# Router logits computed with the tokens as the stationary operand

**Trace summary.** How to read it: one execution, slowest core, us unless ns; L and a number is a source line. 1 busy time by engine, 2 the same in 40 slices (tenths; PEclk the granted TensorE clock), 3 DMA queues, 4 the chain that set the end, 5 groups by cost and what they waited for, 6 DMA issues and landing times.

```text
span 885.5 us, 14668 instructions
## 1 busy us (share of the span) xinstructions
PE 835.6 (94%) x5262; PEld 728.2 (82%) x5262; DVE 590.9 (67%) x1284; ACT 387.7 (44%) x717; POOL 329.8 (37%) x251
## 2 busy tenths in 40 slices
PE   8788999999999999999998999999999999999990
PEld 7464775877868868588677899999999999999990
DVE  4675778778778787878878476565656657565340
ACT  5435337344263453633534345353544445453330
POOL 4840303033021330212235803818375472814333
PEclk9997899999999999999999999999999999999995
DMA  6631131411414014131032422334434332421111
GB/s 225 163 96 40 34 97 36 120 32 28 111 37 119 12 38 118 36 74 35 24 120 90 132 87 77 68 106 95 113 83 85 102 81 67 101 64 20 18 19 19
DMA packets 93985, 66.94 MB, mean 76 GB/s; under 512 B 55110, under 2 KB 80892, under 8 KB 93928
## 3 DMA queue, kind: packets, MB, share of 16 engines
q1 hardware_dynamic: 40312, 55.40, 21.9%
q0 software_dynamic: 53088, 10.30, 8.5%
q10 hardware_dynamic: 528, 0.52, 0.2%
HBM read 37.38 MB, written 14.27 MB: 58 GB/s over the span
## 4 chain that ended last, share of the span: by engine, by line
PE 82%; DVE 5%; issue 4%; ACT 3%; POOL 2%; SPq 2%; DMA 1%; DVEq 0%; ACTq 0%; POOLq 0%
PE bank L1606 21%; PE bank L1608 20%; PE bank L1607 20%; PE bank L1730 3%; PE bank L1724 3%; PE bank L1834 2%; PE bank L1835 2%; PE bank L1836 2%; PE bank L1694 2%; DVE row_max L1276 2%; ACT float_data L1096 1%; PE bank L1635 1%; PE bank L1876 1%; ACT probabilities L1096 1%; PE bank L1799 1%
## 5 line engine op out<-in xcount | busy, mean ns | idle before, releaser
L1606 PE MATMUL bank<-split_operands 128*128 128x366 f32 (+4 forms) x1148 | 382.5, 333 | 4.1 <-POOL split_operands L907 2.3
L1608 PE MATMUL bank<-split_operands 128*128 128x366 f32 (+4 forms) x1148 | 377.2, 329 | 0.0
L1607 PE MATMUL bank<-split_operands 128*128 128x366 f32 (+4 forms) x1148 | 377.1, 328 | 0.0
L1606 PEld LDWEIGHTS bank<-split_operands 128*128 128x128 f32 (+1 forms) x1148 | 215.2, 187 | 23.5 <-issue 8.2
L1608 PEld LDWEIGHTS bank<-split_operands 128*128 128x128 f32 (+1 forms) x1148 | 214.8, 187 | 12.1
L1607 PEld LDWEIGHTS bank<-split_operands 128*128 128x128 f32 (+1 forms) x1148 | 215.3, 188 | 9.7
L1014 POOL DMA_INDIRECT out<-float_data,scatter_now x42 | 125.6, 2992 | 180.1 <-DVE float_data L1569 97.4
L1589 DVE TENSOR_TENSOR hidden<-bank,float_data 128x366 f32<-128x366 f32 x112 | 60.5, 540 | 114.0 <-PE bank L1608 113.8
L1195 ACT ACTIVATE float_data<-bank 128x366 f32<-128x366 f32 x112 | 53.5, 478 | 113.4 <-PE bank L1608 113.4
L1192 ACT CAST split_operands<-hidden 128x366 fp32r<-128x366 f32 x112 | 55.7, 497 | 68.6 <-DVE hidden L1589 68.6
L989 POOL DMA_INDIRECT float_data<-z_scratch,gather_now x42 | 72.3, 1721 | 14.1 <-issue 12.9
(11 more groups left out here) (157 smaller groups left out, 1070.7 us busy)
## 6 DMA issues: line engine op xcount, KB each, us to landing
float_data<-in_L_ffn_W SPq DMA_DIRECT2D x21, 1024.0 KB, 8.0
split_operands<-split_operands SPq DMA_DIRECT2D x96, 128.0 KB, 2.3
float_data<-in_x SPq DMA_DIRECT2D x8, 512.0 KB, 4.6
z_scratch<-float_data SPq DMA_DIRECT2D x8, 512.0 KB, 3.2
out<-float_data SPq DMA_DIRECT2D x7, 512.0 KB, 2.9
split_operands<-split_operands SPq DMA_DIRECT2D x8, 192.0 KB, 3.8
float_data<-in_L_ffn_W1s SPq DMA_DIRECT2D x2, 512.0 KB, 9.6
float_data<-in_L_ffn_W3s SPq DMA_DIRECT2D x2, 512.0 KB, 7.8
```

The source lines that it names most:

```text
L1606: pe.matmul(o, lhs[0], rhs[0], start=first, stop=False)
L1607: pe.matmul(o, lhs[0], rhs[1], start=False, stop=False)
L1608: return pe.matmul(o, lhs[1], rhs[0], start=False, stop=last)
```

**Timings so far.**

- median of 3 runs: 886.61 us (880.01 to 887.75)
- profiled execution: 887.22 us, span 885.5 us
- TensorE matmuls (PE): busy 835.6 us, 94% of the span
- TensorE weight loads (PEld): busy 728.2 us, 82%
- VectorE (DVE): busy 590.9 us, 67%
- ScalarE (ACT): busy 387.7 us, 44%
- GpSimd (POOL): busy 329.8 us, 37%

**Computes.**

```python
h = _layernorm(x, ln_g, ln_b).reshape(Tn, D)      # 4096 x 256
logits = h @ Wr                                   # Wr: 256 x 7
top_vals, top_idx = jax.lax.top_k(logits, TOP_K)  # TOP_K = 2
gates = jax.nn.softmax(top_vals, axis=-1)
...
shared = jax.nn.silu(h @ W1s) * (h @ W3s) @ W2s
out = routed + SHARED_SCALE * shared
```

**Change tried.** The tokens become the stationary operand: for each of a block's four tiles of 128 tokens, four matmuls load 128 x 128 of `hTs` as weights and stream the 14 router columns, so that the logits come out token by expert. The step on ScalarE and the step of transposes go; VectorE reads the logits from the bank of the matmuls, in the same place of its list. The bank is 3 in place of 4 for all blocks but the first.

```diff
 def logits_bank(b):
-    return 6 if b.at(0) else 4
-def logits_T_bank(b):
-    return 7 if b.at(0) else 3
+    return 6 if b.at(0) else 3
...
-        def logits(b):                       # ScalarE
-            act.wait_ge(sig["lg_ready"], b.n + 1)
-            act.copy(lgs, bank[logits_bank(b)][0:2 * E, :]).then_inc(sig["lgs_ready"], 1)
...
-        def logits_T(b):                     # VectorE
-            dve.wait_ge(sig["lgT_ready"], b.n + 1)
+        def logits_out(b):
+            dve.wait_ge(sig["lg_ready"], b.n + 1)
             dve.wait_ge(sig["r_onehots"], b.i)
-            parts = bank[logits_T_bank(b)][:, 0:64].rearrange("p (t e) -> p t e", t=TT)
+            parts = bank[logits_bank(b)][:, 0:64].rearrange("p (t e) -> p t e", t=TT)
...
             pe.wait_ge(sig["hl_ready"], (b.n + 1) * KD)   # TensorE
-            for k in range(KD):
-                for j in range(2):
-                    mm = pe.matmul(bank[logits_bank(b)][0:2 * E, :], wrs[:, k, :], hTs[b.c][:, j, k], start=(k + j == 0),
-                                   stop=(k + j == 2))
+            for t in range(TT):
+                at = slice(t * P, (t + 1) * P)
+                o = bank[logits_bank(b)][:, 16 * t:16 * t + 2 * E]
+                for k in range(KD):
+                    pe.matmul(o, hTs[b.c][:, 0, k, at], wrs[:, k, :], start=(k == 0), stop=False)
+                    mm = pe.matmul(o, hTs[b.c][:, 1, k, at], wrs[:, k, :], start=False, stop=(k == KD - 1))
             mm.then_inc(sig["lg_ready"], 1)
-
-        def logits_T(b):
-            pe.wait_ge(sig["lgs_ready"], b.n + 1)
-            apart(pe)
-            for t in range(TT):
-                mm = pe.transpose(bank[logits_T_bank(b)][:, 16 * t:16 * t + 2 * E], lgs[:, t * P:(t + 1) * P],
-                                  ident[0:2 * E, 0:2 * E])
-            mm.then_inc(sig["lgT_ready"], 1)
```

More of the change, by code:

```diff
@@ L172, in second_period @@
     do("logits", f)
-    do("logits_T", f)
+    do("logits_out", f)
     do("first_scores", b)
@@ L199, in second_period @@
     down(3)
-    do("logits_T", b)
+    do("logits_out", b)
     do("pick", b, 0)
@@ L595, in build @@
     lower = sb("earlier_tokens", [P, P])
-    lgs = prob[3][0:2 * E, 0]
     tbo = af(19, D)
@@ L659, in build @@
     scores_ready exp_done pv_done pv_read norm_step attn_done ah_ready al_ready oproj_ready x1_ready mv2_ready rstd2_pre rstd2_ready
-    z_ready z_stored zT_ready hh_ready hf_ready hl_ready lg_ready lgs_ready lgT_ready lg_low lg_done
+    z_ready z_stored zT_ready hh_ready hf_ready hl_ready lg_ready lg_low lg_done
     a_ready b_ready sil_done gmul_done gh_ready gl_ready acc_ready acc_done out_stored0 out_stored1
@@ L1182, in _ @@
                            "transpose_x": transpose_x, "queries_out": queries_out, "maxima_T": maxima_T,
-                           "transpose_z": transpose_z, "logits": logits, "up": up, "last_hidden": last_hidden,
+                           "transpose_z": transpose_z, "up": up, "last_hidden": last_hidden,
                            "gate_exps": gate_exps, "first_pieces": first_pieces,
@@ L1540, in _ @@
                            "stats_x": stats_x, "scale_x": scale_x, "scores": scores, "transpose_x": transpose_x,
-                           "project_out": project_out, "queries_out": queries_out, "norm2": norm2, "transpose_z": transpose_z, "logits_T": logits_T,
+                           "project_out": project_out, "queries_out": queries_out, "norm2": norm2, "transpose_z": transpose_z, "logits_out": logits_out,
                            "maxima": maxima, "up": up, "last_hidden": last_hidden, "shared_out": shared_out,
@@ L1885, in _ @@
                           "first_scores": first_scores, "scores": scores, "project": project, "transpose_z": transpose_z, "logits": logits,
-                          "logits_T": logits_T, "up": up, "down": down, "count": count, "place": place,
+                          "up": up, "down": down, "count": count, "place": place,
                           "first_tokens": first_tokens})
```

**Outcome.** Run time went up by 0.63%.

The kernel with the change took 889.08 us (median of 15 runs, 886.73 to 890.77), the kernel before 882.40 us (median of 15 runs beside them, 880.01 to 888.19). The ratio on record is 1.0063, with a 95% interval of 1.0043 to 1.0083, so slower by some 0.6% (the two medians alone give 1.0076, the two means 1.0054). The predicted 888 us is near the time and its range holds it; the step from before was predicted as 2 us and is larger.

A forecast was written before the change was run, and what follows sets the result against it. TensorE was taken to bound the kernel: 2.5 us more over eight blocks for the narrow products, less 0.48 us won back in the first block, about 2 us more on 886.61 us, so 888 us, range 882 to 893.

The forecast's parts named there:

- TensorE's time is what counts: Where the change acts, TensorE, busy nine tenths of nearly every slice, bounds the kernel; waits come only second.
- The price of the narrow products: Per block, sixteen products take 1.7 us against 1.38 us before: 0.3 us more, 2.5 us over eight blocks.
- The first block: Only there the chain of waits passes through ScalarE's copy, so dropping the copy wins back 0.48 us.
- VectorE's reading of the logits keeps its time: VectorE's readout of the logits keeps its place in its queue and so its time; no cost counted.
- The sum: Over the whole kernel, all terms together make it about 2 us slower.
- the 7.7 us between the runs of before: Spread of the earlier runs of the whole kernel; the predicted change of about 2 us was said to lie below it.
- The feared way to 900 us: Each narrow product costs its full 0.19 us load: 1.7 us more per block, 13 us in all; slower by over 1%: 0.07.

The follow-up runs named there:

- second set: Later runs on one chip: kernel before, unchanged, 19 runs, median 882.33 us; kernel with the change, 10 runs, median 888.96 us, ratio 1.0052.

**Why the prediction was right in its range, and where it fell short.**

The kernel got slower by 0.6% for two reasons. One is the mechanism that was predicted: in each of the seven later blocks sixteen weight loads hold TensorE longer than four wide products and four transposes did, 1.81 us against 1.38 us in the last block. With the first block left in its old form and the other seven changed, runs of the same group of clock were 2.9 to 3.2 us slower than before. The other was not foreseen, and is the larger: before, about half of the runs take about 881 us and the others 887 (8 of the 15 beside the change), and where the clock of each run is on record those near 881 us are the ones in which TensorE keeps a mean clock of 0.982 to 0.988 (10 of 19 in a second set); with the change all of 25 runs took 886.3 us or more, at 0.978 or less. That is 3.2 us of the 4.8 us between the means. The runs point to the first block as what takes the runs near 881 us away: with only that block changed no run of ten came under 883 us, where 11 of 25 runs of before did, though two kept 0.980 and took 883.9 us; with only that block unchanged three of ten kept 0.980 or more. How it does so is open.

Point by point:

- **That TensorE's time is what counts** held in the seven later blocks up to the last block's logits. ScalarE's busy time fell from 387.7 to 383.9 us without the copies, and no later block was faster for it. The delay is about the same at the end of the expert stage (1.85 us) as ahead of it (1.93 us).
- **The price of the narrow products** was put at 1.7 us for sixteen, from loads 0.106 us apart; they came 0.113 us apart, 1.81 us, and each later block cost 0.40 to 0.43 us where 0.3 was said. Right in kind, small in size: the loads it was taken from had 122 columns and these have 128, and 0.106 us scaled by the columns is 0.111 us, an estimate. The Trainium skill ("TensorE: Matmul & The Clock Gate", section "LDWEIGHTS (loading the stationary operand)") gives a load by its columns, P / 1.2 ns, from which 107 ns is the estimate for 128 columns; the spacing in the trace, 113 ns, agrees within 6%, while one load is shown there with 192 ns.
- **The first block** was forecast with its products 0.3 us dearer, as in the others, and the copy's 0.48 us won back, under 0.2 us net. The two traces show 0.47 us net at the attention scores, 0.30 us of it left ahead of the second block. The copy did give back its 0.48 us, on ScalarE, whose table load came that much sooner behind the logits; the dearer products cost nothing there, as TensorE waits for ScalarE's exponentials anyway, 1.24 us. The ten runs with that block alone changed were 1.3 us faster in the lower group, about 0.6 us of which goes with their clock.
- **That VectorE's reading of the logits keeps its time** because it keeps its place in its queue failed in the last block. The reading stands behind a step that waits for TensorE, and in front of that now lie all 1.81 us of router products, where before the transposes came after it. VectorE was 1.90 us late there and TensorE 1.38 us; TensorE's wait for the counting that follows grew from 1.09 to 1.63 us, and these 0.54 us stay to the end. The sum had no such term.
- **The sum** of about 2 us lies between what the measurements make of the change: 1.6 us against the upper group of runs (888.96 less 887.34), 0.9 us in the second set, 2.9 us by the two traces lined up. So its size is right within this spread, but its terms are not: each later block was 0.1 us too cheap, and the last block's 0.54 us were missing.
- **The step that failed most** is the one that took the 7.7 us between the runs of before as a spread to be ignored. It is two groups with the clock between them: three runs were too few to see it (two upper, one lower), so 886.61 us stood for a kernel whose median over 15 runs is 882.40 us. The question whether the change would move the clock was not asked. The step upward was predicted as about 2 us and was 4.8 us between the means. That the time itself came within 1.1 us of the forecast is in part luck: the forecast started 4.2 us above the later median, and the change leaves only the upper group.
- **The feared way to 900 us**, each load at its full 0.19 us, did not come: loads of 192 ns started 0.113 us apart.

What in the first block lets the clock stay up was not settled. A copy with TensorE's stop put back into the changed kernel left no run of ten at a mean clock of 0.980 or more, where 10 of 19 runs of before had it beside them. The sixteen products added to the kernel before left four of ten, though in its trace TensorE no longer stood at the copy. So neither the lost stop nor the narrow products are enough alone. What is left, the absence of the wide products and transposes or the moment at which the scores begin, was not tried apart. In the one trace of a run at 0.988, the 17 us at 1.2 GHz that the other traces of before show behind the first logits are missing, but so is a short stretch before 60 us, ahead of all that the change touches; in that run at least, the difference began earlier.

**What to carry to other kernels.**

Making the long operand stationary saved the transposes but did not pay here: a product with 14 streamed columns took the spacing of its 128-column loads, 0.113 us, so sixteen of them (1.81 us) were dearer than four products of 512 columns and four small transposes (1.38 us). Moving work on the critical engine ahead of something that another engine waits for can cost more than the work itself, if the critical engine later waits for that engine: 0.54 us in the last block. Where runs of one kernel lie in two groups, look at the granted clock of each before taking a median of three; a change of a few microseconds has to be compared group by group, and its effect on how many runs fall in each told apart. A copy on an engine with time to spare was worth removing only where the critical engine's wait went through it, here once in eight blocks.

**What was not expected of the hardware.**

The granted clock of TensorE differs from run to run of one and the same kernel, 0.971 to 0.988 in its mean, and goes with nearly all of the spread: 880 us at 0.988, 882 at 0.982, some 887 at 0.975. The rows show two levels, 1.2 and 2.4 GHz. The Trainium skill ("TensorE: Matmul & The Clock Gate", Part 1, the HAM clock gate) states these two, and that the number of matmuls that run at the low one at a kernel's start varies between runs of one kernel. Between the traces of the kernel before, it varies here in the midst of the kernel too: one of four, that at 0.988, lacks the low stretch from 79 us on. TensorE can be busy in every slice and still at 1.2 GHz: from 80 to 90 us it was busy all 10 us at a clock of 0.50, with products of 77 rows by 32 columns and of 112 rows by 77; eight of the former took 1.94 us there and 1.06 us in a run that kept 2.4 GHz. And the share of runs at the high clock is not the same in every set: on one chip none of ten runs of before had it, though a single further run there had 0.988; on two others 11 of 25 and 10 of 19 had it. Whether that is the chip or chance was not tried.
